# The output bias of a routed expert block: from a TensorE product to a DMA load and a VectorE addition

**Profiler page.** The page is one execution under the profiler, slowest core; times in us unless marked ns, Lnnn a source line. Parts: engine busy times, 40 slices in busy tenths (PEclk is TensorE's granted clock), DMA queues, the critical chain, the costliest instruction groups (busy, mean ns, idle before and its releaser), DMA issues.

```text
span 684.5 us, 9034 instructions
## 1 busy us (share of the span) xinstructions
PE 633.3 (93%) x3367; PEld 522.9 (76%) x3368; DVE 373.9 (55%) x601; ACT 204.2 (30%) x324; POOL 186.4 (27%) x226
## 2 busy tenths in 40 slices
PE   3799999989999978899999999999999999996945
PEld 2688778868999856788888888888888888885831
DVE  7999477679654468623323422422423423365967
ACT  2466645537333415610111111111111111103241
POOL 5633674136554344120020020020020020025212
PEclk9999999899999998999999999999999999998987
DMA  6031252627474656202001001001010010220006
GB/s 216 33 123 71 89 186 78 230 69 271 143 258 129 256 197 235 92 1 62 0 4 59 1 9 52 0 17 44 0 28 33 0 48 14 70 87 28 16 2 123
DMA packets 28830, 57.75 MB, mean 84 GB/s; under 512 B 3348, under 2 KB 8230, under 8 KB 28664
## 3 DMA queue, kind: packets, MB, share of 16 engines
q1 hardware_dynamic: 24456, 43.86, 18.7%
q0 software_dynamic: 4336, 13.37, 6.4%
HBM read 39.66 MB, written 17.56 MB: 84 GB/s over the span
## 4 chain that ended last, share of the span: by engine, by line
PE 78%; DVE 8%; DMA 4%; issue 4%; ACT 3%; POOL 2%; SPq 0%; DVEq 0%; POOLq 0%; ACTq 0%
PE bank L1453 73%; PE bank L1467 2%; DMA wc_raw<-wc_in 1%; PE bank L1704 1%; DMA bias<-bias_in 1%; DVE oh_rows L969 1%; PE bank L1505 1%; DVE qtmp_x L1373 1%; DVE oh_cols L969 1%; DMA mixed<-y_dram 1%; PE bank L1733 1%; DVE xq L1378 1%; DVE stats L925 1%; ACT xh L720 1%; ACT wc_hi L708 1%
## 5 line engine op out<-in xcount | busy, mean ns | idle before, releaser
L1453 PE MATMUL bank<-c_hi,AT 128*128 128x512 f32 x448 | 176.0, 393 | 0.0
L1453 PE MATMUL bank<-c_lo,AT 128*128 128x512 f32 x448 | 175.5, 392 | 0.0
L708 ACT ACTIVATE c_hi<-b,degs 128x512 fp32r<-128x512 f32 x56 | 40.5, 724 | 259.5 <-DVE b L1290 259.2
L1290 DVE SCALAR_TENSOR_TENSOR b<-bank,degs,b 128x512 f32<-128x512 f32 x56 | 42.0, 750 | 120.9 <-PE bank L1453 116.9
L1453 PE MATMUL bank<-wc_hi,xT_hi 128*128 128x512 f32 x256 | 101.3, 396 | 2.2 <-DVE xT_lo L931 2.0
L1453 PE MATMUL bank<-wc_lo,xT_hi 128*128 128x512 f32 x256 | 100.5, 393 | 0.0
L1453 PE MATMUL bank<-wc_hi,xT_lo 128*128 128x512 f32 x256 | 100.4, 392 | 0.0
L1453 PEld LDWEIGHTS bank<-c_hi,AT 128*128 128x128 f32 x448 | 85.0, 190 | 17.6
L1453 PEld LDWEIGHTS bank<-c_lo,AT 128*128 128x128 f32 x448 | 84.8, 189 | 17.6
L611 POOL TENSOR_TENSOR wc_lo<-wc_raw,wc_hi 128x2048 fp32r<-128x2048 f32 x6 | 27.6, 4606 | 251.2 <-ACT wc_hi L708 251.2
L1285 DVE TENSOR_TENSOR b<-bank,b 128x512 f32<-128x512 f32 x56 | 38.6, 689 | 89.1 <-PE bank L1453 89.0
(11 more groups left out here) (251 smaller groups left out, 1036.5 us busy)
## 6 DMA issues: line engine op xcount, KB each, us to landing
exp_raw<-w_in SPq DMA_DIRECT2D x16, 512.0 KB, 5.9
wc_raw<-wc_in SPq DMA_DIRECT2D x8, 1024.0 KB, 5.4
at_dram<-at_stage SPq DMA_DIRECT2D x16, 256.0 KB, 2.2
AT<-at_dram SPq DMA_DIRECT2D x8, 512.0 KB, 5.8
mixed<-y_dram SPq DMA_DIRECT2D x16, 256.0 KB, 5.5
x<-x_in SPq DMA_DIRECT2D x8, 256.0 KB, 6.9
x_dram<-xrows SPq DMA_DIRECT2D x8, 256.0 KB, 2.0
x_spill<-x SPq DMA_DIRECT2D x8, 256.0 KB, 4.0
```

The source lines that it names most:

```text
L708: nc.scalar.activation(out_ap, in_ap, ACT.Copy, scale=scale).then_inc(done, 1)
L1290: return nc.vector.scalar_tensor_tensor(bs[i][:, m, :], bank[4 + m % banks][:, :], degs[:, factor, m:m + 1], bs[i][:, m, :], ALU.mult, ALU ...
L1453: return nc.tensor.matmul(out_ap, lhsT, rhs, start=start, stop=stop)
```

**Timings so far.**

- time, median of 3 runs: 687.25 us (683.76 to 689.24)
- profiled execution, its own time: 686.26 us
- profiled execution, span: 684.5 us
- mean granted TensorE clock: 0.973
- PE busy: 633.3 us (93%)
- DVE busy: 373.9 us (55%)
- ACT busy: 204.2 us (30%)
- POOL busy: 186.4 us (27%)
- evictions of the 23 blocks (L1210): start 160.6 to 242.8 us
- PE busy from 160 to 230 us: all of it, in every stretch of 10 us
- granted clock, 160 to 250 / 250 to 260 / 260 to 270 us: 1.00 / 0.90 / 0.76

**Task.**

```python
x = x + gcn(layernorm(x), edges)                 # 1024 nodes x 512
x = x + ffn(layernorm(x))                        # mixture of experts, top 2 of 8, and a shared expert
x = x + cheb(layernorm(x), edges)                # 8 Chebyshev terms
x = x + fp8_linear(layernorm(x))

def ffn(x, Wg, bg, W1, b1, W2, b2, Ws1, bs1, Ws2, bs2):
    weights, selected = top_k(x @ Wg + bg, 2)
    comb = scatter(softmax(weights), selected)    # [token, expert]
    h = relu(einsum('sbd,edf->sbef', x, W1) + b1)
    y = einsum('sbef,efd->sbed', h, W2) + b2      # b2: [8, 512], the bias this change is about
    out = einsum('sbe,sbed->sbd', comb, y)
    return out + 0.5 * (relu(x @ Ws1 + bs1) @ Ws2 + bs2)
```

**Modification.** The last term of a block's output product is dropped. SyncE reads the block's expert from a new row `blk_expert` and loads that expert's row of b2 into all 128 partitions of the block's output buffer; the eviction then adds the PSUM bank to the buffer. The ring of output buffers has four in place of three, and the load of block b waits for the scatter of block b - 4 (before, the eviction of block b waited for the scatter of block b - 3). The first 12 bias loads stand on SyncE behind the last two experts' loads, the others behind the two halves of the AT loads and ahead of the first Chebyshev weights. Four semaphores are merged into others.

```diff
 PARKED = 2
 BR = P
 LOW = 32
-XS, YS = 5, 3
+XS, YS = 5, 4
 BEHIND = 4
 LOAD_LANE = (0, 1, 0, 1, 2, 0, 3, 1)
 LOAD_TURN = (1, 1, 2, 2, 1, 3, 1, 3)
...
         spread = at("spread", [P, P, 2], BF16, 203.25)
         places = at("places", [1, BLKS], I32, 203.75)
         picks = at("picks", [BR, BLKS + 1], F32R, 203.875)
+        blk_expert = at("blk_expert", [1, BLKS], I32, 203.25)
 
         xb_hi = at("xb_hi", [P, 2, D], F32R, 32)
         xb_lo = at("xb_lo", [P, 2, D], F32R, 36)
...
         yb_done = sem("yb_done")
         yb_kept = sem("yb_kept")
         scattered = [sem(f"scattered{i}") for i in range(YS)]
+        bias_ld = [sem(f"bias_ld{i}") for i in range(YS)]
         shared_done = sem("shared_done")
         x_summed = sem("x_summed")
         at_back = sem("at_back")
...
             sp.wait_ge(exp_hi_done, 4)
             load_expert(5)
             load_expert(7)
+
+            def yb_scattered(b):
+
+                sp.wait_ge(scattered[b % YS], 16 * (b // YS + 1))
+
+            def load_bias(b):
+
+                if b >= YS:
+                    yb_scattered(b - YS)
+                e = sp.value_load(blk_expert[0:1, b:b + 1], min_val=0, max_val=NR - 1)
+                sp.dma_start(yb[:, b % YS, :], b2_in[bass.ds(e, 1), :].rearrange("e n -> (e n)").partition_broadcast(P)).then_inc(bias_ld[b % YS], 16)
+
+            sp.wait_ge(places_ready, 1)
+            for b in range(NB + YS):
+                load_bias(b)
+
             def load_cheb(s):
 
                 sp.wait_ge(wchi_done, s)
...
                 sp.wait_ge(yb_done, (NB, 2 * NB + 1)[part])
                 for k in range(part * NB // 2, (part + 1) * NB // 2):
                     sp.dma_start(AT[:, k, :].bitcast(F32), at_dram[:, k, :]).then_inc(at_back, 16)
+                for b in range(*((NB + YS, 2 * NB + YS + 1), (2 * NB + YS + 1, BLKS))[part]):
+                    load_bias(b)
             sp.wait_ge(yb_done, 2 * NB + 2)
             sp.dma_start(wc_raw0[:, :, :], wc_in[0].rearrange("(k p) n -> p k n", p=P)).then_inc(wc_ld, 16)
-            for i in range(YS):
-                sp.wait_ge(scattered[i], 16 * ((BLKS - i + YS - 1) // YS))
+            for b in range(BLKS - YS, BLKS):
+                yb_scattered(b)
             for m in range(NB):
                 for c in range(TOP):
                     sp.dma_start(mixed[c][:, m, :], y_dram[c * N + m * P:c * N + (m + 1) * P, :]).then_inc(x_ld[m], 16)
...
             link(nc.vector.tensor_scalar(expert[:, 0:BLKS], begun_n[:, :], 1.0, None, ALU.subtract))
             nc.vector.tensor_scalar(picks[:, 0:BLKS], expert[:, 0:BLKS], number_mod[0:BR, 0:1], None, ALU.is_equal)
             link(nc.vector.tensor_scalar(moved[:, :], expert[0:1, 0:BLKS], float(PARKED), 3.0, ALU.is_ge, ALU.mult))
+            nc.vector.tensor_copy(blk_expert[:, :], expert[0:1, 0:BLKS])
             nc.vector.tensor_tensor(places[:, :], expert[0:1, 0:BLKS], moved[:, :], ALU.add).then_inc(places_ready, 1)
             dve.wait_ge(big_all, 1)
             link(nc.vector.tensor_reduce(mult_max_all[0:1, :], bank[6][0:1, 0:P], AX_X, ALU.max))
...
 
             def block_out(b):
                 dve.wait_ge(yb_done, b + 1)
-                if b >= YS:
-                    dve.wait_ge(scattered[b % YS], 16 * (b // YS))
-                nc.vector.tensor_copy(yb[:, b % YS, :], bank[1 + b % 2][:, :]).then_inc(yb_kept, 1)
+                dve.wait_ge(bias_ld[b % YS], 16 * (b // YS + 1))
+                nc.vector.tensor_tensor(yb[:, b % YS, :], bank[1 + b % 2][:, :], yb[:, b % YS, :], ALU.add).then_inc(yb_kept, 1)
 
             def cheb_lo(s, k):
                 dve.wait_ge(wchi_done, s + 1)
...
                     t.append((hi, weights(where, 1, 0, f)))
                     t.append((hi, weights(where, 1, 1, f)))
                     t.append((lo, weights(where, 1, 0, f)))
-                t.append((picks[:, b:b + 1].broadcast_to([BR, P]), b12[:, F:]))
                 product(bank[1 + b % 2][:, :], t).then_inc(yb_done, 1)
 
             def place_of(b):
```

The merged semaphores (`off_ready`, `off_row`, `wcol_ready`, `deg1_kept`) are counted on in this way:

```diff
-                    pool.wait_ge(deg1_kept, 1)
+                    pool.wait_ge(dinv1_ready, 1)
...
-                        act.wait_ge(dinv1_ready, 1)
+                        act.wait_ge(dinv1_ready, 2)
```

More of the change, by code:

```diff
@@ L306, in build @@
         idx_kept = sem("idx_kept")
-        off_ready = sem("off_ready")
-        off_row = sem("off_row")
         path_ready = sem("path_ready")
@@ L312, in build @@
         index_rows = sem("index_rows")
-        wcol_ready = sem("wcol_ready")
         tab_ready = sem("tab_ready")
@@ L386, in build @@
         deg1_done = sem("deg1_done")
-        deg1_kept = sem("deg1_kept")
         deg1_pow = sem("deg1_pow")
@@ L950, in _ @@
             link(nc.vector.tensor_scalar(off[:, 3:4], off[:, 1:2], -1.0, -float(BELOW), ALU.mult, ALU.add))
-            nc.vector.tensor_tensor(off[:, 0:1], off[:, 2:3], off[:, 3:4], ALU.max).then_inc(off_ready, 1)
+            nc.vector.tensor_tensor(off[:, 0:1], off[:, 2:3], off[:, 3:4], ALU.max).then_inc(idx_rows, 1)
             dve.wait_ge(idx_turned, 1)
@@ L957, in _ @@
             nc.vector.tensor_copy(sT[:, :].rearrange("p (t h) -> p t h", h=2), turned[:, 1, :, :]).then_inc(idx_kept, 1)
-            dve.wait_ge(off_row, 1)
+            dve.wait_ge(idx_turned, 2)
             link(nc.vector.tensor_reduce(offall[:, :], bank[3][0:1, 0:P], AX_X, ALU.max))
@@ L1023, in general_path @@
                 link(nc.vector.tensor_tensor(wcol[:, 3:4], wcol[:, 1:2], wcol[:, 2:3], ALU.subtract))
-                nc.vector.tensor_scalar(wcol[:, 3:4], wcol[:, 3:4], 1.0, None, ALU.max).then_inc(wcol_ready, 1)
+                nc.vector.tensor_scalar(wcol[:, 3:4], wcol[:, 3:4], 1.0, None, ALU.max).then_inc(diag_ready, 1)
                 dve.wait_ge(index_rows, 2)
@@ L1256, in _ @@
                     nc.vector.tensor_scalar(degs[:, DEG_POS, :], bank[4][:, 0:NB], 0.0, None, ALU.is_gt)
-                    nc.vector.tensor_scalar(degs[:, DEG1, :], bank[4][:, 0:NB], 1e-30, None, ALU.max).then_inc(deg1_kept, 1)
+                    nc.vector.tensor_scalar(degs[:, DEG1, :], bank[4][:, 0:NB], 1e-30, None, ALU.max).then_inc(dinv1_ready, 1)
                 if m < NB:
@@ L1274, in _ @@
                     nc.vector.tensor_scalar(degs[:, NEG_DINV1, :], degs[:, DINV1, :], -1.0, None, ALU.mult).then_inc(dinv1_ready, 1)
-                    dve.wait_ge(dinv1_ready, 1)
+                    dve.wait_ge(dinv1_ready, 2)
                 if m >= 5:
@@ L1485, in _ @@
             last.then_inc(idx_turned, 1)
-            pe.wait_ge(off_ready, 1)
-            nc.tensor.transpose(bank[3][0:1, 0:P], off[:, 0:1], ident[:, :]).then_inc(off_row, 1)
+            pe.wait_ge(idx_rows, 3)
+            nc.tensor.transpose(bank[3][0:1, 0:P], off[:, 0:1], ident[:, :]).then_inc(idx_turned, 1)
             def y_block(m):
@@ L1557, in general_path @@
                 mm(bank[3][0:NW, 0:2 * PAIRS], ones_w[:, :], diag[:, :, :], True, True).then_inc(index_rows, 1)
-                pe.wait_ge(wcol_ready, 1)
+                pe.wait_ge(diag_ready, 3)
                 mm(bank[3][0:1, 0:NW + 1], wcol[:, 3:4], tri[:, :], True, True)
@@ L1817, in cheb @@
                         turn(2, m + 2)
-                pe.wait_ge(deg1_kept, 1)
+                pe.wait_ge(dinv1_ready, 1)
                 def step(s, i, final=False):
```

**Forecast.** TensorE was taken to bound the expert blocks, with VectorE as full in the first five. The sum 687.25 + 7 + 5 - 3.6 + 1 = 696.6 us was taken as 695.5, range 687 to 702.

**After the run.** Change in run time: +3.6%.

The changed kernel takes 711.23 us (708.12 to 712.5), the kernel before 687.31 us on the same chip: the ratio is 1.0359, with a 95% interval of 1.0326 to 1.0391. The change costs 24 us where 8 were forecast (695.5 against 687.25).

A forecast was written before the change was run, and what follows sets the result against it.

The forecast's parts named there:

- What the removed product is worth: Expert blocks: the product costs its pitch, 0.24 us; gain counted as 3.1 us in 13 TensorE-bound blocks, 0.5 after.
- the first five blocks gain nothing: First five expert blocks: VectorE is as full as TensorE, so only some 18 blocks gain.
- The eviction stays as long: Eviction on VectorE: adding a PSUM bank and a buffer takes as long as the copy, about 0.69 us.
- The first bias behind the two experts: First eviction, 160.59 us: its bias, queued behind experts 5 and 7, lands near 168; TensorE stops, about +7 us.
- The AT reloads slip likewise, but have slack: AT loads on SyncE: they are delayed like the Chebyshev load, but have slack; no cost given.
- The Chebyshev load behind the last bias: After block 17: the load waits on SyncE for block 18's scatter; 13.8 in place of 9.05 us, about +5.
- The clock: Block stage: two stops of TensorE may lower its granted clock for a while, +1 us, an estimate.
- strongest way to the other side: Block stage: small bias loads overtake large ones, Chebyshev load finds a free queue, nothing stalls: 683 us; no separate chance.

**Why the prediction was wrong: the direction held, the size did not.**

The main cause of the measured 24 us is the place of the new bias loads (256 KB each) in SyncE's order, among the large loads of the experts' weights, of the adjacency matrix AT and of the first Chebyshev weights. With the same 23 loads, the same bytes and the same ring of four, but the loads of AT spread between bias loads, the first two bias loads ahead of the two experts and the Chebyshev load ahead of the last bias loads, the kernel took 687.77 us against 686.27 before, in place of 711.23 against 687.31. In the changed kernel the order makes three stops of TensorE, and the clock falls in or behind each.

- **What the removed product is worth** was forecast as its pitch of 0.24 us in the blocks that TensorE bounds, 3.6 us in the sum. The block period fell from 3.81 to 3.59 us, and with the product alone dropped the kernel took 683.44 against 685.46 us. The mechanism was right; the size was 1.1 to 1.6 us too large (the gain is 2.0 us by the medians, 2.5 us by the ratio of 0.9964), of which the longer wait for the Chebyshev load, 1.51 in place of 0.83 us, is 0.7 us. That the first five blocks gain nothing was right: their period stayed 3.80 us.
- **The eviction stays as long** with an addition as with a copy: 0.69 us both. Right.
- **The first bias behind the two experts** was forecast to land near 168 us and to cost 7 us. It landed at 168.1, behind experts' loads that took up to 11.7 us, and VectorE stood 6.07 us. Right.
- **"The AT reloads slip likewise, but have slack"** is the step that failed. AT slipped: its first half was issued at 186.6 us before, with block 7's eviction, and at 204.9 after, 9.8 us behind that eviction. Nothing waited for it, but the question was what stands behind AT. The bias of block 12 was issued behind these four loads of 512 KB, took 11.33 us and stopped VectorE for 6.52 us. With the four loads issued one at a time between bias loads, the ratio fell from 1.0359 to 1.0268. The prediction gave this stop nothing.
- **The Chebyshev load behind the last bias** was forecast to land 5 us later against the eviction of block 17; it landed 11 us later. From that eviction to the landing it took 9.1 us before (224.72 to 233.78) and 20.0 us after (239.16 to 259.12), where the sum had 13.8. The wait was seen, its size was not: the terms were those of quiet stretches, 2.75 us for the scatter and 5.4 for the load. The second half of AT had slipped too: it was issued 3.8 us ahead of block 17's eviction before (220.9) and 1.2 us behind it after (240.4), so that it now ran beside the scatter. Beside it the scatter took 6.37 and the load 7.91 us, 6.1 us more together. The kernel before already showed such sizes behind the same loads: 8.2, 7.0 and 4.9 us for the scatters of blocks 16 to 18 and 9.05 us for the Chebyshev load itself. ScalarE stood 12.21 us for it.
- **The clock** was given 1 us. Three stops, not two, brought stretches at a mean granted clock of 0.75, 0.69 and 0.64. The two blocks after the first stop took 1.4 us more than the same two before (8.95 against 7.60), those after the second 1.8 us more than undisturbed blocks (8.93 against 7.17), and TensorE's run of 19 products after the third 5.28 us where 20 took 3.24 before: about 5 us in all. The Trainium skill, page "TensorE: Matmul & The Clock Gate", section "What's actually happening", says that the slow clock is the default and that activity releases it; the trace agrees, with the pair of products at 0.63 us 3.8 us after a stop and 0.40 us in steady work.

The stage adds up: 6.1 + 6.5 + 11.4 (12.21 less the 0.83 that was there) + 5.2 for the clock is 29.2 us. The product alone dropped shortened the stretch from first gather to last eviction by 3.3 us (95.4 to 92.2). Less that, the sum is 25.9 us, or 25.2 with the 0.7 us that the longer Chebyshev wait took from the 3.3 given back; the stretch grew by 26.0 us (95.4 to 121.5). After it the kernel is 1.2 us shorter, and the blocks begin 1.4 us later in the profiled execution; over the profiled executions of all variants the first gather starts at 147.4 to 148.8 us.

The prediction's strongest way to the other side was that the small loads overtake the large ones and nothing stalls. It did not happen: the first bias loads behind the large ones took 10.86 and 11.33 us, where the shortest of the 23 took 3.0 us. But the plain opposite, that the added traffic itself is the cost, did not hold either as the main cause: about 22 of the 24 us go with another order. What it does cost is the rest of the gain: in the reordered kernel five waits of 0.4 to 2.2 us for a bias and 2.8 us for the Chebyshev weights turn a kernel that could be 0.4% faster into one that is 0.2% slower.

Moving only the first four bias loads ahead of the experts gained nothing (ratio 1.0356), since ScalarE then stood 4.54 us for expert 5. Issued from GpSimd with SyncE's order as before, the bias loads cost 1.4%: each waits for a scatter, which took up to 9.81 us beside the AT loads, and a gather delayed at the start stopped TensorE for 3.00 us. Whether a deeper ring would absorb these round trips was not tried.

**What to carry to other kernels.**

In this kernel a small load that replaced work on the chip was as late as the large loads issued ahead of it in its queue made it; before adding one, list what stands ahead of it and behind it at each date, and when each of them is needed. Take durations of transfers from rows of the stretch where they will run: the Chebyshev load of 1 MB took 5.4 us in the median and 13.7 us directly behind 2 MB of AT. Bulk loads with slack did least harm issued one at a time between urgent small ones, and a wait put into an issuing engine's order holds back everything behind it, also loads that need not wait.

**What was not expected of the hardware.**

- A scatter from GpSimd's queue took 2.75 us in quiet, 6.37 and 9.81 us while loads of 512 KB from SyncE's queue were in flight, and up to 8.2 us beside them in the kernel before.
- A bias load reads one row of 2 KB and writes 256 KB. The page counts the full size as read: 45.69 MB read from HBM against 39.66 MB before, that is, 6.03 MB for 23 loads of 256 KB.
- In the stretch with the second half of AT, the Chebyshev weights and two bias loads, with the Chebyshev load issued ahead of the last two bias loads, the core moved 377 to 442 GB/s for 10.5 us; the load of 1 MB issued into it took 13.7 us.
